# Copying the first products into the accumulators, and adding x and b2 in the recurrence

### What does this kernel compute?

```python
xn = _layernorm(x, axis=-1)
x = x + attn(xn, Wq, Wk, Wv, Wg, Wgk1, Wgk2, bgk2, Wo, g_norm_weight) + ffn(xn, w1, b1, w2, b2)

def ffn(x, w1, b1, w2, b2):          # x [8, 2048, 1024], w1 [1024, 4096], w2 [4096, 1024]
    h = relu(einsum('bsd,dw->bsw', x, w1) + b1)
    return einsum('bsw,wd->bsd', h, w2) + b2

def attn(...):                       # 4 heads; a scan over the 2048 tokens
    S = S * exp(g_t)[:, None] + k_t[:, None] * v_t[None, :];  o_t = q_t @ S
    o = rms_norm(o) * silu(g)
    return o.reshape(b, n, h * dv) @ Wo
```

### What was edited?

The accumulators no longer start as x + b2. In the first eight units the products 1, 6, 5 and 4, which are the first to reach their half rows, are copied there. Each row of x is loaded in the recurrence into one of two new buffers, where GpSimd adds b2 to it and then adds the sum to the row's accumulator; the output projection's add waits for that. The b2 tile moves and is loaded at the end of the second layer.

```diff
-    b2bc = put(144, "b_b2bc", [128, D])
+    b2bc = put(202.5, "k_b2bc", [128, D])
+    xr = [put(160 + 4 * i, f"k_xr{i}", [128, D]) for i in range(2)]
...
-            if n < 8:
-                v.wait_ge(s_b2, row_no[j])
...
-            v.tensor_tensor(out=acc[j][:, dsl], in0=b_bank(n, i)[:], in1=acc[j][:, dsl],
-                            op=ALU.add).then_inc(s_add, 1)
+            if n < 8 and i in (1, 6, 5, 4):
+                v.tensor_copy(acc[j][:, dsl], b_bank(n, i)[:]).then_inc(s_add, 1)
+            else:
+                v.tensor_tensor(out=acc[j][:, dsl], in0=b_bank(n, i)[:], in1=acc[j][:, dsl],
+                                op=ALU.add).then_inc(s_add, 1)
...
+            v.wait_ge(s_b2, 2 * j + 2)
             v.wait_ge(s_w, 2 * (NH * j + NH - 1) + dp + 1)
...
-        def add_b2(rows):
-            for j in rows:
-                gp.wait_ge(s_x[j], 32)
-                gp.wait_ge(s_b2in, 16)
-                gp.tensor_tensor(out=acc[j][:], in0=acc[j][:], in1=b2bc[:],
-                                 op=ALU.add).then_inc(s_b2, 1)
+        def add_x(j):
+            gp.wait_ge(s_x[j], 32)
+            gp.wait_ge(s_b2in, 16)
+            gp.tensor_tensor(out=xr[j % 2][:], in0=xr[j % 2][:], in1=b2bc[:], op=ALU.add).then_inc(s_b2, 1)
+            gp.wait_ge(s_b2, 2 * j + 1)
+            if j < JC:
+                gp.wait_ge(s_add, 7 * NB)
+            else:
+                gp.wait_ge(s_out[j % JC], 32 * (j // JC))
+            gp.tensor_tensor(out=ac[j % JC][:], in0=ac[j % JC][:], in1=xr[j % 2][:],
+                             op=ALU.add).then_inc(s_b2, 1)
...
-        for i in range(NI - NH):
+        gp.wait_ge(s_vl, 7 * NW)
+        gp.dma_start(out=b2bc[:], in_=b2_l.broadcast_to([128, D])).then_inc(s_b2in, 16)
+        for i in range(NI):
             h = i % NH
+            if h == 1:
+                add_x(i // NH)
+            if i >= NI - NH:
+                continue
...
-        for j in (5, 2, 6, 3, 7):
-            load_acc(j)
         load_w2(2)
         load_w2(3)
-        for j in row_order:
-            if j not in (0, 1, 4, 5, 2, 6, 3, 7):
-                load_acc(j)
...
+        def load_xr(j):
+            if j > 1:
+                sy.wait_ge(s_b2, 2 * j - 2)
+            sy.dma_start(out=xr[j % 2][:], in_=x_hbm[j * C:(j + 1) * C, :]).then_inc(s_x[j], 16)
+
+        load_xr(0)
...
+            if i % NH == 0 and j + 1 < NJ:
+                load_xr(j + 1)
```

More of the change, by code:

```diff
@@ L258, in build_program @@
     rows_of = lambda n: (8 * bunits[n][1] + bunits[n][2], 8 * bunits[n][1] + JC + bunits[n][2])
-    row_order = [r for n in range(8) for r in rows_of(n)]
-    row_no = {r: n + 1 for n, r in enumerate(row_order)}
     NP = 16
@@ L1548, in gpsimd_prog @@
             f = q - Q0F
-            if q == NQ - 2:
-                gp.dma_start(out=b2bc[:], in_=b2_l.broadcast_to([128, D])).then_inc(s_b2in, 16)
             if q >= NQ - 2:
                 w2_sums(q - NQ + 2)
-            if q == NQ - 1:
-                add_b2((0, 4, 1))
             gp.wait_ge(s_r21, q + 1)
@@ L1566, in gpsimd_prog @@
             gp.tensor_tensor(out=b21[:], in0=b21[:], in1=S2b[:], op=ALU.add).then_inc(s_S4, 1)
-        add_b2((5,))
         for p in range(2):
@@ L1574, in gpsimd_prog @@
             g = bunits[min(n, NB - 1)][0]
-            if 0 < n < 7:
-                add_b2(rows_of(n + 1))
             if n < NB and n % 8 in W2_SUM and g + 1 < NG2:
@@ L1582, in gpsimd_prog @@
             if n == 8:
-                gp.wait_ge(s_b2, NJ)
                 gp.memset(triu[:], 1.0).then_inc(s_triu, 1)
@@ L1659, in load_w2 @@
                          in_=w2_l[w]).then_inc(s_w2in[w % 2], 16)
-        def load_acc(j):
-            sy.dma_start(out=acc[j][:], in_=x_hbm[j * C:(j + 1) * C, :]).then_inc(s_x[j], 16)
         def store_h(q, part):
@@ L1719, in sync_prog @@
                 load_w2(1)
-                load_acc(0)
-                load_acc(4)
                 load_h(0)
-                load_acc(1)
             if q == NQ - 1:
```

### Where does the old version spend its time?

The page is one execution under the profiler, slowest core; times in us unless marked ns, Lnnn a source line. Parts: engine busy times, 40 slices in busy tenths (PEclk is TensorE's granted clock), DMA queues, the critical chain, the costliest instruction groups (busy, mean ns, idle before and its releaser), DMA issues.

```text
span 2939.7 us, 49063 instructions; the slowest of 8 cores (2925.1 to 2939.7 us)
## 1 busy us (share of the span) xinstructions
PE 2749.9 (94%) x15592; PEld 1539.5 (52%) x15592; DVE 1617.9 (55%) x2366; ACT 1111.7 (38%) x2136; POOL 791.1 (27%) x645
## 2 busy tenths in 40 slices
PE   3789999999888889999999978999999999999999
PEld 2678888886333334444444433444444445555554
DVE  5754444442655655777777676666666443433343
ACT  4655555554443434444444421231111033333332
POOL 3531111110323322333333345441110022222221
PEclk7999999999988889999999989999999999999999
DMA  4122222221222232333333366794333764444441
GB/s 143 49 90 87 87 87 87 87 95 39 65 82 84 72 93 90 130 131 133 136 130 134 133 208 208 199 228 146 129 130 116 240 224 130 130 130 130 130 122 47
DMA packets 171479, 361.03 MB, mean 123 GB/s; under 512 B 10080, under 2 KB 108400, under 8 KB 163040
## 3 DMA queue, kind: packets, MB, share of 16 engines
q1 hardware_dynamic: 164032, 333.48, 34.8%
q0 software_dynamic: 7200, 24.41, 3.3%
HBM read 217.14 MB, written 140.51 MB: 122 GB/s over the span
## 4 chain that ended last, share of the span: by engine, by line
PE 81%; DVE 6%; issue 4%; DMA 4%; ACT 3%; POOL 1%; SPq 0%; ACTq 0%; DVEq 0%; POOLq 0%
PE pb L438 8%; PE pb L440 8%; PE pb L442 8%; PE pb L426 6%; PE pb L428 6%; PE pb L429 6%; PE pb L518 6%; PE pb L520 6%; PE pb L521 6%; PE pb L604 4%; PE pb L603 4%; PE pb L602 4%; DMA b_h<-h_d 3%; DVE q_g L795 1%; DVE a_w1c L680 1%
## 5 line engine op out<-in xcount | busy, mean ns | idle before, releaser
L438 PE MATMUL pb<-a_xc,a_w1c 128*128 128x512 bf16 x1344 | 523.2, 389 | 7.0 <-ACT a_b L1020 4.1
L440 PE MATMUL pb<-a_xc,a_w1c 128*128 128x512 bf16 x1344 | 522.5, 389 | 0.0
L442 PE MATMUL pb<-a_xc,a_w1c 128*128 128x512 bf16 x1344 | 519.8, 387 | 0.0
L929 DVE TENSOR_TENSOR f_acc<-pb,f_acc 128x512 f32<-128x512 f32 x448 | 304.6, 690 | 239.0 <-PE pb L521 228.3
L518 PE MATMUL pb<-b_w2c,b_h 128*128 128x512 bf16 x896 | 344.1, 384 | 33.3 <-DMA b_h<-h_d 20.3
L520 PE MATMUL pb<-b_w2c,b_h 128*128 128x512 bf16 x896 | 344.2, 384 | 0.0
L521 PE MATMUL pb<-b_w2c,b_h 128*128 128x512 bf16 x896 | 343.8, 384 | 0.0
L426 PE MATMUL pb<-a_w1c,a_xc 128*128 128x256 bf16 x896 | 248.4, 277 | 30.6 <-ACT v_b L1020 28.3
L426 PE MATMUL pb<-a_wvg,a_xc 128*128 128x256 bf16 x896 | 245.6, 274 | 7.6 <-ACT v_b L1020 4.6
L428 PE MATMUL pb<-a_w1c,a_xc 128*128 128x256 bf16 x896 | 248.6, 277 | 0.0
L429 PE MATMUL pb<-a_w1c,a_xc 128*128 128x256 bf16 x896 | 248.5, 277 | 0.0
(11 more groups left out here) (197 smaller groups left out, 4702.1 us busy)
## 6 DMA issues: line engine op xcount, KB each, us to landing
b_h<-h_d SPq DMA_DIRECT2D x64, 896.0 KB, 4.7
h_d<-a_h SPq DMA_DIRECT2D x32, 1280.0 KB, 5.2
k_rb<-rb_d SPq DMA_DIRECT2D x64, 640.0 KB, 4.6
rg_d<-v_gs SPq DMA_DIRECT2D x64, 256.0 KB, 2.2
rb_d<-v_st SPq DMA_DIRECT2D x64, 256.0 KB, 2.4
a_w1f<-w_l SPq DMA_DIRECT2D x16, 1024.0 KB, 6.2
h_d<-a_h SPq DMA_DIRECT2D x32, 512.0 KB, 5.5
b_w2f<-w_l SPq DMA_DIRECT2D x16, 1024.0 KB, 8.9
```

The source lines that it names most:

```text
L438: te.matmul(out, W[:, i - 1, 0, ks], X[:, i - 1, 0, :, k, :], start=(fresh and k == 0), stop=False, skip_group_check=True)
L440: te.matmul(out, W[:, i - 1, 0, ks], X[:, i - 1, 1, :, k, :], start=False, stop=False, skip_group_check=True)
L442: last = te.matmul(out, W[:, i - 1, 1, ks], X[:, i - 1, 0, :, k, :], start=False, stop=(k == 3), skip_group_check=True)
```

### How long did it take before?

| what | before |
|---|---|
| time, median of 3 runs (lowest to highest) | 3033.58 us (2944.23 to 3051.56) |
| the profiled execution's own time | 2941.27 us |
| its span on the slowest core, which the profile shows | 2939.7 us |
| TensorE matmul busy | 2749.9 us (94%) |
| VectorE busy | 1617.9 us (55%) |
| ScalarE busy | 1111.7 us (38%) |
| GpSimd busy | 791.1 us (27%) |
| share of TensorE in the chain that ended last | 81% |
| DMA traffic | 361.03 MB, mean 123 GB/s |

### What happened to the run time?

New time over old: 0.988, so faster.

| | before | after |
|---|---|---|
| time, median of 6 runs (lowest to highest) | 2998.31 us (2944.23 to 3304.72) | 2921.32 us (2910.15 to 3383.84) |
| the profiled execution's own time | 2941.27 us | 2916.29 us |
| its span on the slowest core | 2939.7 us | 2914.8 us |
| TensorE matmul busy | 2749.9 us | 2736.7 us |
| VectorE busy | 1617.9 us | 1615.8 us |

The ratio of the times is 0.988, with a 95% interval from 0.9832 to 0.9928: the kernel is 1.2% faster, about 35 us (21 to 49) of 2944. Both kernels have single executions in which some cores are granted a lower TensorE clock and which take up to 16% longer; the ratio leaves them out, the medians in the table don't. The two profiled executions differ by 25 us.

What follows compares the result with a forecast made beforehand. The prediction took hidden activations queued behind x loads to bound the kernel at the turn between feed-forward layers. From 2944.23 us it subtracted 18 us and charged nothing for the recurrence: 2926 us, range 2900 to 3020 us.

Steps and rivals of the forecast that it cites:

- What bounds the kernel at the turn of the layers: From 1750 to 1790 us TensorE idles 15.0 us, awaiting hidden activations queued behind x loads.
- the 21 us named: Turn of the layers: thirteen x loads, 6.8 MB, take some 21 us; hidden activations should land up to that much earlier.
- The size of that term: Turn of the layers: 18 us gained of 20.1, from 15.0 us idle time and 5.1 us low clock.
- two weight loads stay ahead: Turn of the layers: two 1 MB weight loads remain before the hidden activations, so 18 of 20.1 us is taken.
- taking out GpSimd's sixteen adds was put at nothing: Turn of the layers: sixteen GpSimd adds of 2.37 us, and VectorE's wait for them, listed as removed without separate gain.
- The base of the forecast: Whole kernel: the lowest time of before, 2944.23 us, from which 18 us is subtracted to give 2926 us.
- The recurrence is free: Recurrence: 76 us of added GpSimd work and 8.4 MB of loads fit beside full TensorE, charged nothing.
- the strongest case for the other side: Recurrence: GpSimd's adds precede the state's low halves; if all 76 us delayed TensorE, the kernel would take 3002 us.
- The copies shorten VectorE a little: First eight units' accumulator writes: copies in place of adds shorten VectorE slightly, off the path; no size given.
- The time: Whole kernel: 2926 us, range 2900 to 3020; chances faster by over 2% 0.03, within 2% 0.92, slower 0.05.

### Why was the prediction right and where it was wrong?

The main cause of the measured gain is the place of the x loads in SyncE's DMA queue. Eight of them stood in one block directly ahead of the hidden activations of the second layer's fifth unit, which landed only at 1785 us, and TensorE idled 15 of the 40 us from 1750 to 1790 us. "The second layer" is here the time from VectorE's first to its last write of an accumulator, median of the cores: 610.6 us before, 592.9 after. With the x loads left out and GpSimd's adds kept it took 596.7 us, and the kernel 0.9941 of its time (0.9919 to 0.9963). With the loads kept and the last eight of them merely moved in between the loads of hidden activations, it took 597.0 us.

The second cause is GpSimd's adds of b2. Just ahead of the second layer, from VectorE's first subtraction for that layer's weights to its first accumulator write, the kernel before took 30.5 us and the changed one 24.1. With the adds alone left out this took 24.1 us, the second layer still 610.1, and the kernel 0.9957 of its time (0.9931 to 0.9983).

Point by point:

- **What bounds the kernel at the turn of the layers.** The prediction said: the hidden activations, held up by the x loads in the same queue. Right for the larger part, as the moved rows show: 9.9 of the 15.0 idle us were a wait for that load. The other 5.1 were a wait for VectorE's accumulator adds, behind GpSimd's add of a row of x that had landed late. Both waits come from the x loads. Without them the fifth unit's load landed at 1755.4 us and not at 1784.9, sooner by more than the 21 us named. The Trainium skill, *DMA: Bandwidth & Descriptors*, section "Queues, rings and completion order", says that each DMA engine consumes the descriptors of a ring in ring order; by that rule a late row costs whatever stands behind it, and the trace agrees: 13.6 us came back with no byte less.
- **The size of that term.** The prediction took 18 of 20.1 us, which were 15.0 us of idle time and 5.1 us of low clock between 1750 and 1790 us. The second layer became 17.6 us shorter (610.55 against 592.9). Right in size, in part by luck. The 2 us were taken off because two weight loads stay ahead, but in these 40 us nothing was lost to them: TensorE was busy 39.8 us at full clock. And the layer's length varies by some 4 us: an execution with the same second layer, x and b2 left out later on, took 596.6 us, a gain of 14.
- **The sum: taking out GpSimd's sixteen adds was put at nothing.** This is the step that failed. The prediction priced only the 40 us from 1750 on, and listed the adds as removed without a price. Ahead of that, from 1723 to 1733 us, three of VectorE's weight subtractions took 6.4 us more beside three of those adds (2.8 us each instead of 0.68). VectorE's work on the last hidden activations and its first accumulator write stood behind them, and TensorE waited for that write, 7.9 us before and 2.5 after. The term left out is 6.4 us, so the sum should have been 24 and not 18 us. The timed ratio, 21 to 49 us of gain, holds 24 and excludes 18.
- **The base of the forecast.** This failed too. 2926 us was formed from the lowest of three times of before, 2944.23 us, while the median then stood at 3033.58 us. Read against that median it forecasts a gain of 3.5%, which nothing in its sum supports; against the lowest time it forecasts 0.6%, half of the 1.2% measured. The three lowest of the six times of before are 2944.23, 2950.67 and 2963.03 us, so the base lay 6.4 us below the middle one of them, which makes the forecast time too low, while the gain put too small makes it too high. That 2926 comes so near the measured 2921.32 us is therefore partly luck.
- **The recurrence is free.** 16 x 2 GpSimd adds and 8.4 MB were charged with nothing. Right: from the last accumulator write to the end it is 586.2 us with them, without them, and in the kernel before. So the strongest case for the other side, that GpSimd's adds, ahead of the state's low halves in its program, delay TensorE by up to 76 us, did not come about. GpSimd was busy 151 of 400 us in the recurrence with them and 99 without, so they fell into time in which it had been idle.
- **The copies shorten VectorE a little.** Wrong, without effect on the sum: copy and add from PSUM both take 692 ns.
- **The time.** The measured median, 2921.32 us, lies in the range of 2900 to 3020 us, and the change stays within 2%, as was held likeliest. The range was made wide for the spread of single executions, so it says little about the mechanism.

What stays open: the profiles account for 24 us by stretches, 27 by the median span, and the timed ratio's middle is 35 us. Its interval reaches down to 21, so they don't contradict each other, but the runs don't say whether some 10 us more are real. On another occasion the kernel before ran thirteen times, and the ten lowest lay between 2938.13 and 2956.29 us with a median of 2943.6. Against that the four lowest of the changed kernel, 2910.15 to 2921.33 us with a median of 2918.8, are 25 us less, which speaks for the smaller figure. What GpSimd's adds would cost inside the second layer once the loads no longer hide it, up to some 4 us, is not told apart from the variation either.

### What carries over to other kernels?

Ask of every load what stands behind it in its queue: loads whose data are needed late, issued early in one block, delay the one load that the busiest engine waits for, and moving them back can win nearly as much as removing them. Before pricing an elementwise operation on GpSimd as free, look at what VectorE does at that moment: here its subtractions with both inputs in SBUF, the on-chip memory of the tiles, were stretched to the length of GpSimd's adds. When two waits overlap, as the adds' and the load's did, taking out the shorter one alone wins nothing there. The same adds can cost 6 us in one place and nothing in another, so move them to where VectorE's work isn't waited for.

### What did the runs show of the hardware?

VectorE and GpSimd hold each other up, and only in some operations. A 128x512 subtraction with both inputs in SBUF took 0.68 us alone. Beside GpSimd's 128x1024 adds it took 2.8 us, and these took 2.77 us each there and 2.35 us in the recurrence. Beside GpSimd operations that read one tile twice it took 2.38 us, and these took 2.31 us each there against a median of 1.90. So each subtraction lasted about as long as one GpSimd operation. Adds and copies that read PSUM (`f_acc<-pb,f_acc`) stayed at 692 ns, at most 694, in both kernels, also while GpSimd's adds ran from 1755 to 1787 us in the kernel before. In the recurrence the small subtraction of two SBUF tiles shows the same. First the kernel before, then the changed one, tile k_phl at line 959 (ns min/median/max):

```profile
L959 DVE TENSOR_TENSOR k_phl<-k_p,k_phl x64: 291/292/294, 2355.9 to 2916.3; 128x128 bf16<-128x128 f32 x64
```

```profile
L959 DVE TENSOR_TENSOR k_phl<-k_p,k_phl x64: 291/293/2062, 2330.9 to 2891.3; 128x128 bf16<-128x128 f32 x64
```

Its longest went from 294 to 2062 ns. The Trainium skill, *SBUF — State Buffer*, section "Who interferes with whom", says that a VectorE instruction with two SBUF inputs contends with a GpSimd instruction that reads SBUF, and that one with at most one SBUF input does not (outside the two-port modes). The trace agrees on both: 0.68 to 2.8 us for the first kind, 692 ns unchanged for the second.
